# A new order for the first stage of an eight-core attention kernel: rows in four loads, and the feed-forward gate among the first attention units

## What was changed

The rows come in four loads of two tiles, and their statistics in five groups. Transposes of the first stage are done in fp32r on four banks. The small key loads go first on ScalarE's queue, and the router's keys are computed ahead of the transposes. ScalarE takes over the evacuation of query, keys, values and router and the scaling of pr_b; GpSimd takes the split of wa. The other batch's rows, the tables and the low-rank weights are loaded later, behind loads and swaps of the lumps. Lumps 4 and 5, half of weff, the products with the auxiliary values and the whole gate go behind the first scores: `ffn_after(t)` of each engine runs them in unit t. The auxiliary product is copied to SBUF by ScalarE (aux_sb, 8 copies, new). The gate is stored in two halves, and the loads of wo wait two units longer.

```diff
-AUX_LOADS, MIX_LOADS, TABLE_LOADS = 11, 4, 3
-STAT_GROUPS = ((0, NT // 2), (NT // 2, NT), (NT, NBATCH * NT))
+KEY_LOADS, AUX_LOADS, MIX_LOADS, TABLE_LOADS = 5, 6, 4, 3
+XG, ABOVE = 2, 336
+STAT_GROUPS = ((0, 2), (2, 4), (4, 6), (6, 8), (NT, NBATCH * NT))
...
-                    out += [(1, "q", 0, 0, 1), (3, "q", 0, 1, 1), (6, "q", 0, 2, 1), (9, "q", 0, 3, 1)]
+                    out += [(3, "q", 0, 0, 1), (5, "q", 0, 1, 1), (7, "q", 0, 2, 1), (9, "q", 0, 3, 1)]
...
-        G0_AT = {0: (1, 2, 3), 1: (4, 5), 2: (6, 7)}
+        G0_LIN_AT = {2: (0, 1, 2), 3: (3, 4, 5), 4: (6, 7)}
+        G0_TANH_AT = {3: (0, 1, 2), 4: (3, 4), 5: (5, 6), 6: (7,)}
+        G0_AT = {4: (0,), 5: (1, 2, 3), 6: (4, 5), 7: (6, 7)}
+        G0_STORE_AT = {5: 0, 7: 1}
...
             load_item(0)
+            load_x(2)
+            load_x(3)
             load_item(1)
...
-            sp.dma_start(pr_x[:], x_view[:, NT:, :]).then_inc(s["other_loaded"], 16)
...
             load_item(3)
+            sp.dma_start(pr_x[:], x_view[:, NT:, :]).then_inc(s["other_loaded"], 16)
             swap(1)
...
 # TensorE
+            pe.wait_ge(s["key_loaded"], 16 * KEY_LOADS)
+            pe.matmul(bank(O)[:, 0:P], pr_wrT[:], pr_keysT[:], start=True, stop=True).then_inc(s["router_key_psum"], 1)
+            pe.wait_ge(s["router_key_done"], 1)
+            pe.matmul(bank(O)[:, 0:P], pr_wr[:], pr_rkT[:], start=True, stop=True).then_inc(s["router_key_psum"], 1)
...
+            def ffn_after(t):
+
+                if t == 0:
+                    lump(4)
+                    weff(2)
+                    weff(3)
+                    pe.wait_ge(s["ln_done"], 1)
+                    pe.wait_ge(s["aux_v_done"], 2)
+                    pe.matmul(bank(O)[:, NT:NT + 2], pr_ones[:], pr_sm[:, 6 * NBATCH * NT:6 * NBATCH * NT + 2], start=True, stop=True)\
+                        .then_inc(s["ln_sum_psum"], 1)
+                    for t in range(4):
+                        aux(t)
+                elif t == 1:
+                    pe.wait_ge(s["gelu_out"], 1)
+                    pe.wait_ge(s["half_norm_ready"], 1)
+                    for t in range(NT):
+                        last = pe.matmul(psum[:, O, t:t + 1], zt[:, t * P:(t + 1) * P], wu2_c[:], start=True, stop=True)
+                    last.then_inc(s["learned_psum"], 1)
+                    lump(5)
+                    for t in range(4, NT):
+                        aux(t)
...
 # VectorE
+            for k in range(4):
+                dve.wait_ge(s[f"x_loaded{k}"], 16)
+                var0(k, xn)
+                if k > 0:
+                    xn0(k - 1)
+                if k > 1:
+                    lo_of(2 * k - 4, 0, xT_hi, xT_lo)
+                    lo_of(2 * k - 3, 0, xT_hi, xT_lo)
+            xn0(3)
...
-                dve.tensor_scalar(pr_b[:, k, :], pr_b[:, k, :], pr_mix[:, k:k + 1], None, ALU.mult).then_inc(s["mix_scaled"], 1)
...
 # ScalarE
+            for k in range(2):
+                act.activation(pr_b[:, k, :], pr_b[:, k, :], ACT.Copy, scale=pr_mix[:, k:k + 1]).then_inc(s["mix_scaled"], 1)
...
+            def aux_copy(t):
+
+                act.wait_ge(s["aux_psum"], t + 1)
+                act.activation(aux_sb[:, t, :], psum[:, TA + t % 2, :], ACT.Copy).then_inc(s["aux_copied"], 1)
```

More of the change, by code:

```diff
@@ L94, in build @@
         k_st = sbuf(ctx, "k_st", [P, NT, KV1, 2, HS], R)
+        before_acc = ExitStack()
+        with before_acc:
+            aux_sb = sbuf(before_acc, "aux_sb", [P, NT, E])
         acc = sbuf(ctx, "acc", [P, NT, E])
@@ L155, in build @@
                 zt = sbuf(pha, "zt", [P, S])
+                sc_words = ExitStack()
+                with sc_words:
+                    sc_r = sbuf(sc_words, "sc_r", [P, NT, P], R)
                 sc = sbuf(pha, "sc", [P, NT, P])
@@ L159, in build @@
                 top8 = sbuf(pha, "top8", [P, NT, TOPK])
[L160 to L166, removed]
+                pr_sm = sbuf(pha, "pr_sm", [P, 8 * NBATCH * NT])
+                pr_st = sbuf(pha, "pr_st", [P, NBATCH * NT, 6])
+                pr_mh = sbuf(pha, "pr_mh", [P, NBATCH * NT])
+                pr_ones = sbuf(pha, "pr_ones", [P, P])
+                pr_cs = sbuf(pha, "pr_cs", [P, 2, 2])
+                pr_mix = sbuf(pha, "pr_mix", [P, 2])
+                pr_keysT = sbuf(pha, "pr_keysT", [P, P])
+                pr_wr = sbuf(pha, "pr_wr", [P, P])
+                pr_wrT = sbuf(pha, "pr_wrT", [P, P])
+                pr_rkT = sbuf(pha, "pr_rkT", [P, P])
+                pr_avT = sbuf(pha, "pr_avT", [P, EC, P])
+                pr_wvdT = sbuf(pha, "pr_wvdT", [P, EC, P])
+                pr_wvuT = sbuf(pha, "pr_wvuT", [P, E])
+                pr_avd = sbuf(pha, "pr_avd", [P, P])
+                pr_mask_k = sbuf(pha, "pr_mask_k", [P, 2, P])
+                pr_mask_q = sbuf(pha, "pr_mask_q", [P, 512])
+                above = sbuf(pha, "above", [P, ABOVE])
+                pr_w = sbuf(pha, "pr_w", [P, EC, E])
+                xn_words = ExitStack()
+                with xn_words:
+                    xn_r = sbuf(xn_words, "xn_r", [P, NT, E], R)
                 xn = sbuf(pha, "xn", [P, NT, E])
@@ L238, in build @@
             "x_loaded1",
+            "x_loaded2",
+            "x_loaded3",
             "other_loaded",
@@ L411, in item_list @@
                     out.append((t + 5, "k", g + 1, 0))
-                out += [(t + 6, "o", g, 0), (t + 6, "o", g, 1), (t + 7, "o", g, 2), (t + 8, "o", g, 3)]
+                out += [(t + x, "o", g, j) for j, x in enumerate((8, 8, 9, 9) if g == 0 else (6, 6, 7, 8))]
                 if g + 1 < KV0:
@@ L543, in _, with load_x @@
             xb = x_view[:, 0:NT, :]
-            for h in range(2):
-                rows = slice(NT // 2 * h, NT // 2 * h + NT // 2)
-                sp.dma_start(xn[:, rows, :], x_view[:, rows, :]).then_inc(s[f"x_loaded{h}"], 16)
+            def load_x(k):
+                rows = slice(XG * k, XG * k + XG)
+                sp.dma_start(xn[:, rows, :], x_view[:, rows, :]).then_inc(s[f"x_loaded{k}"], 16)
+            load_x(0)
+            load_x(1)
             w_src = {"q": a["wq"], "k": a["wk"], "v": a["wv"], "o": a["wo"]}
@@ L578, in _ @@
             load_item(3)
+            sp.dma_start(pr_x[:], x_view[:, NT:, :]).then_inc(s["other_loaded"], 16)
             swap(1)
+            for dst, src in ((pr_mask_k, "mask_k"), (pr_mask_q, "mask_q"), (cs1, "cs1")):
+                sp.dma_start(dst[:], a[src]).then_inc(s["tables_loaded"], 16)
             load_item(4)
+            for dst, src in ((pr_a, "lora_a"), (pr_b, "lora_b"), (pr_cs, "mix")):
+                sp.dma_start(dst[:], a[src]).then_inc(s["mix_loaded"], 16)
             swap(2)
+            sp.dma_start(pr_w[:], a["w_ffn1"]).then_inc(s["mix_loaded"], 16)
             swap(3)
+            load_item(5)
             swap(4)
@@ L593, in _ @@
                     swap(LUMP_AT[t])
-                if t == max(G0_AT):
-                    sp.wait_ge(s["g0_ready"], 1)
-                    sp.dma_start(g0b, xn[:]).then_inc(s["g0_stored"], 16)
+                if t in G0_STORE_AT:
+                    h = G0_STORE_AT[t]
+                    rows = slice(NT // 2 * h, NT // 2 * h + NT // 2)
+                    sp.wait_ge(s["g0_ready"], h + 1)
+                    sp.dma_start(g0b[:, rows, :], xn[:, rows, :]).then_inc(s[f"g0_stored{h}"], 16)
                 while loaded < NI and ITEMS[loaded - 2][0] <= t:
@@ L603, in _ @@
             sp.wait_ge(s["w_ready"], NI)
-            sp.wait_ge(s["g0_stored"], 16)
+            for h in range(2):
+                sp.wait_ge(s[f"g0_stored{h}"], 16)
             sp.dma_start(g_s[:], g0b[:, 0:NT - 1, :]).then_inc(s["gx_loaded"], 16)
@@ L652, in split_lo @@
             def split_lo(n):
-                _, kind, _, j = ITEMS[n]
+                _, kind, g, j = ITEMS[n]
                 hi, lo = w_slot(kind, j)
                 pool.wait_ge(s["w_hi_done"], n + 1)
+                if kind == "o" and g == 0:
+                    pool.wait_ge(s["g0_stored1"], 16)
                 pool.tensor_tensor(lo, staged(n, kind), hi.bitcast(F), ALU.subtract).then_inc(s["w_ready"], 1)
@@ L685, in _ @@
             rstd(0)
+            rstd(1)
+            pool.wait_ge(s["wa_hi_done"], 1)
+            pool.tensor_tensor(wa_lo[:], wa_f[:], wa_hi[:].bitcast(F), ALU.subtract).then_inc(s["wa_lo_done"], 1)
+            rstd(2)
             split_lo(0)
-            rstd(1)
+            rstd(3)
             split_lo(1)
@@ L825, in weff @@
                     pe.wait_ge(s["mix_scaled"], 2)
-                elif c < EC - 1:
-                    pe.wait_ge(s["z_ready"], c)
+                if c < 2:
+                    pe.wait_ge(s["z_ready"], c + 1)
                 else:
-                    pe.wait_ge(s["weff_done"], 1)
+                    pe.wait_ge(s["weff_done"], c - 1)
                 for k in range(2):
-                    last = pe.matmul(bank(WEFF_BANKS[c]), pr_a[:, k, c * P:(c + 1) * P], pr_b[:, k, :], start=(k == 0), stop=(k == 1))
```

(178 more changed lines are left out.)

182 lines of the change are left out of this document (61 added, 121 removed).

## What the kernel has to compute

```python
xn = _layernorm(x, axis=-1)                       # x: 2 x 1024 x 512
s = _L0_attn_ref(xn, Wq, Wk, Wv, Wo)              # 32 heads of 128, 8 key heads, band |i - j| < 128 left out
g = _silu(_L0_ffn_ref(xn, ...))
x = x + s * g
...                                               # second layer: causal attention, 32 heads of 16, and
                                                  # x @ W.T + bias + sum over e of coeffs*scales * (x A_e B_e)

def _L0_ffn_ref(...):
    query = hidden_states @ Wq.T
    router_scores = (query @ Wr.T) @ (aux_keys @ Wr.T).T / np.sqrt(RDIM) + log_rel
    top_scores, top_idx = jax.lax.top_k(router_scores, 8)       # of 128
    attn = (query . aux_keys[top_idx]) / np.sqrt(BOT) + log_rel[top_idx]
    aux_out = softmax(attn) @ aux_values[top_idx] @ Wvd.T @ Wvu.T
    learned = gelu(hidden_states @ Wu1.T + bu1) @ Wu2.T + bu2
    log_var = log1p(var(hidden_states))
    u = clip(0.5 * log_var / (mean(log_var) + 1e-06) + 2.5 * sigmoid(learned), 0.0, 5.0)
    gate = sigmoid(gate_w1 * clip((u - 0.5) / 1.5, 0.0, 1.0) + gate_bias)
    gate = where(gate < 0.05, 0.0, gate)
    return hidden_states + gate[..., None] * aux_out
```

## The kernel as it stood

| | |
|---|---|
| timed runs | 1602.41 us (1598.98 to 1605.83) |
| profiled execution | 1465.58 us |
| its span, slowest core | 1463.8 us |
| TensorE busy | 1408.6 us (96%) |
| VectorE busy | 993.7 us (68%) |
| ScalarE busy | 1050.9 us (72%) |
| GpSimd busy | 563.2 us (38%) |
| mean granted TensorE clock, by core | 0.991 to 0.994 |

### One profiled run, no edit

One profiled execution on the slowest core, in us unless ns is written; L12 is line 12 of the kernel. 1 busy time (PEld: TensorE's weight loads), 2 busy tenths in 40 slices (PEclk: granted clock), 3 DMA queues, 4 the chain that ended last, 5 costly groups with the idle time before them and its releaser, 6 DMA issues.

```text
span 1463.8 us, 25114 instructions; the slowest of 8 cores (1460.8 to 1463.8 us)
## 1 busy us (share of the span) xinstructions
PE 1408.6 (96%) x9376; PEld 1237.4 (85%) x9376; DVE 993.7 (68%) x1984; ACT 1050.9 (72%) x1839; POOL 563.2 (38%) x473
## 2 busy tenths in 40 slices
PE   4989999999999999999999999999999999999987
PEld 3668999999999998999999999998998999887554
DVE  5975667666756666666666676666566777877775
ACT  2557777877768777887677778777677878764664
POOL 2744442544325423543244325432443342634000
PEclk9999999999999999999999999999999999999899
DMA  8232110111102100210011001101111014101000
GB/s 273 56 117 71 37 30 15 51 40 34 30 23 58 38 15 23 58 44 23 23 51 44 23 23 51 44 23 32 34 51 36 17 30 140 55 1 52 2 1 15
DMA packets 34907, 65.31 MB, mean 45 GB/s; under 512 B 5346, under 2 KB 5988, under 8 KB 34404
## 3 DMA queue, kind: packets, MB, share of 16 engines
q1 hardware_dynamic: 34208, 62.99, 15.6%
q10 hardware_dynamic: 580, 0.72, 0.2%
HBM read 38.52 MB, written 3.67 MB: 29 GB/s over the span
## 4 chain that ended last, share of the span: by engine, by line
PE 82%; issue 8%; DVE 6%; ACT 2%; DVEq 1%; DMA 1%; POOLq 0%; POOL 0%; ACTq 0%
PE psum L358 25%; PE psum L360 23%; PE psum L359 23%; PE psum L959 9%; DMA xn<-in_x 1%; DVE stat L1645 1%; ACT pT_hi L1332 1%; ACT probs L1317 0%; PE psum L1155 0%; DVE pT_lo L1660 0%; PE psum L924 0%; DVE xn L1624 0%; DVE xT_lo L1495 0%; DVE kT_lo L1505 0%; DVE st L1689 0%
## 5 line engine op out<-in xcount | busy, mean ns | idle before, releaser
L1660 DVE TENSOR_TENSOR pT_lo<-psum,pT_hi 128x512 fp32r<-128x512 f32 (+1 forms) x512 | 295.6, 619 | 214.9 <-ACT pT_hi L1332 206.3
L1324 ACT ACTIVATE probs<-probs,stat 128x896 f32<-128x896 f32 x256 | 268.3, 1048 | 107.0 <-DVE stat L1652 106.5
L1317 ACT ACTIVATE probs<-psum,stat 128x896 f32<-128x896 f32 x256 | 259.8, 1015 | 46.5 <-DVE stat L1645 46.5
L1645 DVE TENSOR_REDUCE stat<-psum 128x1 f32<-128x896 f32 x256 | 279.4, 1091 | 8.8
L1332 ACT ACTIVATE pT_hi<-psum 128x512 fp32r<-128x512 f32 (+1 forms) x512 | 250.1, 544 | 14.3 <-PE psum L959 11.7
L358 PE MATMUL psum<-pT_hi,v_lo 128*128 128x256 f32 x896 | 250.3, 279 | 4.9 <-issue 4.9
L360 PE MATMUL psum<-pT_hi,v_hi 128*128 128x256 f32 x896 | 250.5, 280 | 0.0
L359 PE MATMUL psum<-pT_lo,v_hi 128*128 128x256 f32 x896 | 249.5, 278 | 0.0
L681 POOL TENSOR_TENSOR qT_lo<-q_f,qT_hi 128x512 fp32r<-128x512 f32 x64 | 83.0, 1297 | 411.0 <-ACT qT_hi L1243 411.0
L358 PE MATMUL psum<-kT_hi,qT_lo 128*128 128x512 f32 (+1 forms) x512 | 204.4, 399 | 0.3 <-ACT probs L1317 0.3
L360 PE MATMUL psum<-kT_hi,qT_hi 128*128 128x512 f32 (+1 forms) x512 | 187.7, 367 | 0.0
(11 more groups left out here) (226 smaller groups left out, 2735.6 us busy)
## 6 DMA issues: line engine op xcount, KB each, us to landing
swp<-raw SPq DMA_DIRECT2D x160, 128.0 KB, 2.3
w_st<-in_wq SPq DMA_DIRECT2D x32, 256.0 KB, 2.7
w_st<-in_wo SPq DMA_DIRECT2D x32, 256.0 KB, 2.7
xn<-in_x SPq DMA_DIRECT2D x2, 1024.0 KB, 11.9
w_st<-in_wk SPq DMA_DIRECT2D x8, 256.0 KB, 2.7
pr_x<-in_x SPq DMA_DIRECT2D x1, 2048.0 KB, 21.2
w_st<-in_wv SPq DMA_DIRECT2D x8, 256.0 KB, 2.6
g_scratch<-xn SPq DMA_DIRECT2D x1, 2048.0 KB, 9.5
```

Of the source, the lines that this page charges most:

```text
L1317: act.activation(probs[:, t % 3, :], psum[:, 2 * (t % 2):2 * (t % 2) + 2, :] .rearrange("p a n -> p (a n)")[:, 0:KEYS], ACT.Exp, bias=stat ...
L1324: act.activation(probs[:, t % 3, :], probs[:, t % 3, :], ACT.Copy, scale=stat[:, 2, t % 4:t % 4 + 1])\
L1645: dve.tensor_reduce(stat[:, 0, t % 4:t % 4 + 1], psum[:, 2 * (t % 2):2 * (t % 2) + 2, :] .rearrange("p a n -> p (a n)")[:, 0:KEYS], AX.X, ...
L1660: dve.tensor_tensor(pT_lo[dst], psum[:, TA + k, 0:n * P].rearrange("p (k n) -> p k n", k=n), pT_hi[dst].bitcast(F), ALU.subtract).then_inc ...
```

## Forecast, written ahead of the run

TensorE was taken to bound nearly the whole execution except its start, where it idles 28.2 us before attention. Terms 5.5 + 5 + 2 gave about 12 us, so 1590 us, less than 1% gained, range 1576 to 1602.

## Measured

Run time went up by 1.2%.

The changed kernel takes 1485.01 us (median of 11 runs, 1482.0 to 1641.77), the kernel before 1473.26 us (median of 10). The ratio is 1.0115, with a 95% interval of 1.0086 to 1.0145. Five of the ten runs of the kernel before take 1465 to 1468 us, as its profiled execution does. The profiled execution of the changed kernel took 1486.74 us. Its cores span 1475.3 to 1484.9 us, where those before span 1460.8 to 1463.8 us.

What follows compares the result with a forecast made beforehand.

Steps and rivals of the forecast that it cites:

- The carried-over difference: Whole kernel: the profiled execution is 137 us shorter than the timed ones, and this difference is carried over unscaled.
- A first wait shorter by 5 to 6 us: First stage: TensorE's 16.0 us wait for normalised rows falls to about 10.5 us with half-megabyte loads and two-tile groups.
- 4 to 6 us less idle time by VectorE's relief and the gate behind the first scores: Before attention: copies, scaling and a split leave VectorE, the gate goes behind the first scores; 4 to 6 us idle go.
- First scores some 30 us earlier, about 20 us of moved TensorE work behind them: Attention start: scores some 30 us earlier, then about 20 us of moved work, two projections and the aux product.
- 5.33 us row: Moved TensorE work behind the first scores: the aux product, put at 5.33 us within the about 20 us.
- 2 us by single-pass transposes and less low-clock time: TensorE: single-pass transposes and fewer matmuls at a low granted clock bring 2 us.
- New waits in the first two units that give some back: First two attention units: new waits, with the other batch's later load, give back some gain; no size given.
- The strongest slower case: First attention units: the gate's small VectorE steps between maxima hold TensorE; 12 us exposed twice, time about 1613 us.

## Afterwards

### Why the prediction was wrong

**The main cause.** The change starts the attention 19 us earlier on the slowest core (18 to 26 us over the cores), but about as much moved TensorE work follows, and the work that it puts behind the first scores sets up new waits in attention units 0 to 11, which take 93.6 us in place of 57.6 us from the maximum of the first to that of the last. With the tail of the gate left out of these units (its product with the auxiliary values, tanh and final multiply, with the gate stored in units 2 and 3, wo loaded in units 6 to 8, and the fourth query block projected earlier), they take 77.0 us, and the kernel 1469.1 us in place of 1485.0 us, where the kernel before takes 1467.2 us. So 16.6 us of the 36.0 us go with the gate's tail, its late store and the late query block. TensorE's idle time from 92 to 300 us gives 12.5 us of them (16.9 against 4.4 us), and matmuls at a lower granted clock (0.89 against 0.96 from 92 to 140 us) the rest, an estimate by difference. The other 19.4 us are nearly all the moved TensorE work itself, whose stretches in the trace of the changed kernel add up to 17.7 us.

**The carried-over difference.** The timed runs stood 137 us above the profiled execution, and the prediction carried that over. This step put the whole range out of reach. Five of the eight later runs of the kernel before took 1465 to 1468 us, beside a profiled 1465.58 us: that is the kernel's usual time. A timed figure 9% above the profile of the same kernel should have been doubted, and the change forecast in microseconds beside the profile.

**A first wait shorter by 5 to 6 us.** It failed where it matters. The first row transposes start at 13.37 us in place of 15.97 us, 2.6 us earlier, and what they wait behind is now the loads of the router's keys (until 11.79 us) and the two matmuls of these. But the first projection needs four tiles, and begins at 24.38 us in place of 22.24 us. On VectorE, the statistics of the third pair of tiles stand ahead of the normalisation of the second, so the second pair waits for the third load (VectorE idle for 2.02 us there), and TensorE then waits 4.3 us for the rounded transposes of tile 3. By the trace, the finer loads came in and the written order of VectorE gave their gain back; no run tried another order.

**4 to 6 us less idle time by VectorE's relief and the gate behind the first scores.** TensorE's idle time up to 92 us fell from 28.2 to 27.1 us only. From 60 to 92 us 5.3 us were won, and from 20 to 60 us 5.1 us were lost. Of the 9.1 us idle there, 6.8 us are the waits for the rounded transposes, and 2.4 us a wait for a weight product (pr_avd): its copy on ScalarE stands behind the router's scores and a logarithm of the statistics, and VectorE now waits 6.7 us for the other batch's rows before it can finish these. The load of these rows alone, put back to an earlier place, took both of these waits away and gave 1481.6 us, by pulling the slowest cores in (slowest span 1478.9 in place of 1484.9 us, fastest 1475.0 in place of 1475.3 us).

**First scores some 30 us earlier, about 20 us of moved TensorE work behind them.** The work was sized right, with 19.4 us measured, although the parts that the prediction names for it do not add up to 20 us: its 5.33 us row is only the second half of the product with the auxiliary values, and half of weff is not named. The start was not: TensorE's first scores came at 72.30 us in place of 91.31 us, 19 us earlier. So the two cancel, and the gain of the first stage was about nothing: even without the gate's tail, unit 11 stands 0.7 us behind the kernel before.

**2 us by single-pass transposes and less low-clock time.** The low-clock time did not fall: the granted clock from 20 to 60 us was 0.92 in place of 0.96, and from 60 to 92 us 0.94 in place of 0.95.

**New waits in the first two units that give some back.** The place and the size were wrong. From 74 to 95 us, in units 0 and 1, TensorE was busy for 20.12 of 21 us. The waits came later:

- 4.5 us ahead of unit 3, whose query block was still being rotated on GpSimd. Projecting it one unit earlier took the wait away, but the kernel still took 1484.2 us, as the waits behind it stayed and one of 1.5 us came up.
- 3.1 us in unit 7, behind three multiplies of the gate that stand ahead of unit 6's reciprocal and maximum on VectorE.
- 5.8 us ahead of the first output projection: the low parts of wo may be written only when the gate's second half is stored. With gate, store and wo one unit earlier the wait was gone and the kernel took 1480.4 us, though a new wait of 2.9 us came up behind the now denser gate. With both edits it took 1478.4 us.

The strongest slower case that the prediction named, the gate's chain of small VectorE steps holding TensorE twice, is near the mark but not it: no wait of TensorE that ends on the small steps shows in the trace. The waits stood behind the late query block, the wide multiplies and the late store.

The Trainium skill, in "PSUM — Partial Sum Buffer", section "Engine vs sequencer instructions", says that the queues of ScalarE, VectorE and GpSimd are strictly first in, first out. The trace agrees: a reciprocal of 0.15 us, whose input ScalarE had finished at 129.16 us, begins at 134.13 us, when the three multiplies ahead of it (2.97 us from 131.24 us) are done.

**What a bubble costs beyond itself.** After the 4.5 us and 5.8 us bubbles, TensorE's 512-wide matmuls followed each other at 0.43 us, then again at 0.23 us: its two levels, 1.2 and 2.4 GHz. The mean granted clock from 92 to 140 us was 0.89, against 0.98 before. The Trainium skill, in "TensorE: Matmul & The Clock Gate", section "Wait — 56ns, not 53.3ns?", has 426.7 ns and 215.7 ns for such matmuls at the two levels; the first agrees with the trace, at the second the trace shows 0.23 us.

**What stays open.** Which of the gate's VectorE steps, ScalarE steps and late store costs how much was not separated. The last 3.4 us of the loss grow evenly from unit 12 to unit 255, with no new wait, and with the gate's tail left out they are the same; a shift of addresses alone produced such a drift in the kernel before, and was not tried alone in the changed kernel.

### What to carry to other kernels

When work is moved from an idle first stage into a stage where one engine is already full, its own time there (here 19.4 us) must be paid from the earlier start (here 19 us), and then the deadlines of what hangs on it must be checked one by one: the first user of each buffer and each query block, in units. Spread elementwise work cost little here as busy time and much as order: 3 us of it ahead of a 0.15 us step became a bubble on the engine that bounds. Finer loads did not help here, as the consumer's written order did not take each piece as it landed.

### What the runs showed of the hardware

A shift of addresses in SBUF alone moved this kernel's time by some 11 us, where the change cost 18. With two small tiles (432 bytes per partition) allocated ahead of the large ones and no instruction changed, the kernel before took 1478.5 us in place of 1467.2 us (medians; the ratio is 1.0053, and its interval of 0.9998 to 1.0108 just reaches no change). The trace is sharper than the times: the 243 units from 12 to 255 took 1151.3 to 1151.7 us on the eight cores, in place of 1139.7 to 1140.3 us. TensorE's products with v went from 278 to 279 ns to 281 to 282 ns each, and from 115.3 to 119.1 ns from start to start, at a granted clock of 1.00 in both. The changed kernel, whose large tiles are shifted by the same two tiles, has 279 to 280 ns. Which pair of addresses matters was not found.

The same load can also land 5 us apart on two cores of the chip: VectorE could begin with the other batch's rows at 43.20 us on core 3 and at 38.17 us on core 4 of the same execution, and the slowest core makes the time.
